# Attention step reordered in a vision transformer tower, and the keys' gates added inside the product that spreads the running maxima

### What is the reference?

```python
x_inner = x @ W_up
x_mlstm, z = jnp.split(x_inner, 2, axis=-1)
...
ig = (if_in @ W_ig + b_ig).transpose(0, 2, 1)[..., None]
fg = (if_in @ W_fg + b_fg).transpose(0, 2, 1)[..., None]
log_f = jax.nn.log_sigmoid(fg)
lfc = ...                                  # running sum of log_f
lfm = lfc - jnp.swapaxes(lfc, -2, -1)      # -inf above the diagonal
logD = lfm + jnp.swapaxes(ig, -2, -1)
mD = jnp.max(logD, axis=-1, keepdims=True)
Dmat = jnp.exp(logD - mD)
C = jnp.einsum('bnsd,bntd->bnst', qh, kh) * DH ** (-0.5) * Dmat
norm = jnp.maximum(jnp.abs(C.sum(-1, keepdims=True)), jnp.exp(-mD))
h = jnp.einsum('bnst,bntd->bnsd', C / (norm + 1e-06), vh)
```

### What does the change do?

The decay is built with one more product per tile, whose stationary operand holds the negated gates of the keys in two parts and whose moving operand is the selection matrix of all four heads; one exponential of 304 columns follows in place of four of 76. The stages are put in another order on three engines, and the preparation of the merged gate weights goes to the end of the first step, with the turned up-projection made by products with a rounded identity. Left out below are the renumbered waits on `s_prep` and the staging of weights in other buffers.

```diff
@@ -83,6 +83,7 @@
...
+        ident_r = sb("ident_r", [128, 128], f32r)
...
         top_parts = sb("top_parts", [AT, R], f32r)
...
@@ -482,11 +485,14 @@
                 def silu_z_of(f, k):
                     act.wait_ge(s_up_mm, 2 * KI * f.n + KI + k + 1)
                     wait(act, s_hst, KI * (f.n - 1))
-                    last = act.activation(silu_z[:, f.p, k, :], fb[k % 2][:, 0:GT], ACT.Silu)
-                    if k == 2:
-                        wait(act, s_gm, 2 * f.n - 1)
-                        last = copy(g_parts[:], fb[0][0:R, GT:GT + 4 * NH * NT])
-                    last.then_inc(s_sz, 1)
+                    if k == 2 and f.n > 0:
+                        mixed_gates(f, fb[0])
+                    act.activation(silu_z[:, f.p, k, :], fb[k % 2][:, 0:GT], ACT.Silu).then_inc(s_sz, 1)
+
+                def mixed_gates(f, bank):
+                    act.wait_ge(s_gm_mm, f.n + 1)
+                    wait(act, s_gm, 2 * f.n - 1)
+                    copy(g_parts[:], bank[0:R, GT:GT + 4 * NH * NT]).then_inc(s_gp, 1)
@@ -530,10 +536,8 @@
                 def decay(a, j):
 
                     act.wait_ge(s_b_mm, NT * a.n + j + 1)
-                    for h in range(NH):
-                        g = NH * j + h
-                        act.activation(cw[:, j, h, :], ab[j][0:R, h * R:(h + 1) * R], ACT.Exp,
-                                       bias=a_gate[:, g:g + 1]).then_inc(s_dmat, 1)
+                    act.activation(cw[:, j].rearrange("p h t -> p (h t)"), ab[j][0:R, 0:GT],
+                                   ACT.Exp).then_inc(s_dmat, 1)
@@ -587,12 +591,12 @@
                         c_t_of(a, 1)
                         c_t_of(a, 2)
                         c_t_of(a, 3)
-                    if f: xn_t_of(f)
-                    if a:
+                        if a.n == 0: mixed_gates(a, mb[0])
                         v_of(a, 0)
                         log_f(a)
                         v_of(a, 1)
-                        v_of(a, 2)
+                    if f: xn_t_of(f)
+                    if a: v_of(a, 2)
                     if m: xn2_t_of(m)
@@ -664,6 +668,9 @@
+                    dve.tensor_copy(ident_r[:], ident[:]).then_inc(s_prep, 1)
+
+                def turn_up():
                     for b in range(2):
                         dve.wait_ge(s_prep_mm, 3 + b)
                         dve.tensor_copy(up_t[:, 2 * b:2 * b + 2, :].rearrange("p k d -> p (k d)"),
...
@@ -741,7 +748,7 @@
 
                 def mixed_gates(f):
 
-                    dve.wait_ge(s_sz, KI * f.n + 3)
+                    dve.wait_ge(s_gp, f.n + 1)
@@ -778,14 +785,19 @@
                     dve.wait_ge(s_at_gate_mm, a.n + 1)
                     dve.tensor_tensor_scan(top_gate[:], resets[:], ab[0][0:AT, 0:R], MASKED,
                                            ALU.add, ALU.max).then_inc(s_scan, 1)
+                    dve.tensor_scalar(gate_parts[:], ab[0][0:AT, 0:R], -1.0, None, ALU.mult).then_inc(s_gate_parts, 1)
                     dve.wait_ge(s_scan, a.n + 1)
                     dve.tensor_copy(top_parts[:], top_gate[:]).then_inc(s_parts, 1)
                     dve.wait_ge(s_parts, 2 * a.n + 1)
                     dve.tensor_tensor(top_parts[LOW:, :], top_gate[LOW:, :], top_parts[LOW:, :].bitcast(f32),
                                       ALU.subtract).then_inc(s_parts, 1)
+                    dve.wait_ge(s_gate_parts, 2 * a.n + 1)
+                    dve.scalar_tensor_tensor(gate_parts[LOW:, :], ab[0][LOW:AT, 0:R], -1.0,
+                                             gate_parts[LOW:, :].bitcast(f32), ALU.mult,
+                                             ALU.subtract).then_inc(s_gate_parts, 1)
 
                 def weigh(a, j):
-                    dve.wait_ge(s_dmat, NH * (NT * a.n + j + 1))
+                    dve.wait_ge(s_dmat, NT * a.n + j + 1)
                     dve.tensor_tensor(cw[:, j], c_t[:, j, :, 0:R], cw[:, j], ALU.mult).then_inc(s_cw, 1)
@@ -946,15 +958,17 @@
                     if m: ln2_stats(m)
                     if f:
                         ln1_stats(f)
+                    if a:
+                        if a.n == 0: mixed_gates(a)
+                        gates_of(a)
+                    if f:
                         xn_of(f)
                         if f.n == 0: split_up()
-                    if a: gates_of(a)
                     if m: xn2_of(m)
+                    if a: log_f(a)
                     if f: xn_lo_of(f)
                     if f and f.n == 0: merge_weights()
-                    if a: log_f(a)
                     if m: xn2_lo_of(m)
-                    if f and f.n == 0: mixed_gate_weights()
                     if a: a_of(a)
                     if f: conv_of(f, 0, (1,))
                     if a: top_gates(a)
@@ -983,11 +997,11 @@
                         norm_2(a, 0)
                         head_stats(a, 0)
                         head_var(a, 0)
+                    if m: expert_act(m, 3)
+                    if a:
                         head_stats(a, 1)
                         head_var(a, 1)
                         norm_2(a, 1)
-                    if m: expert_act(m, 3)
-                    if a:
                         head_stats(a, 2)
                         head_var(a, 2)
                         last_channel(a, 0)
@@ -1004,10 +1018,12 @@
                     if m: base_of(m)
                     if final(e, f, a): sort.late_rows(dve)
                     if a: state(a)
-                    if f: mixed_gates(f)
+                    if f and f.n > 0: mixed_gates(f)
                     if e: embed(e)
                     if a: h2_of(a)
                     if f and f.n == 0:
+                        turn_up()
+                        mixed_gate_weights()
                         centre_values()
                         split_shared()
                         put_gate_columns()
@@ -1033,17 +1049,20 @@
-                    pe.wait_ge(s_w_front, 3 * 16)
+
+                def turn_up():
+                    pe.wait_ge(s_prep, 12)
                     for k in range(KI):
                         for c in range(KD):
                             at = (k % 2) * D + c * 128
-                            last = pe.transpose(ab[2 + k // 2][:, at:at + 128],
-                                                up_raw[:, c, k * 128:(k + 1) * 128], ident[:])
+                            for up_w in (up_hi, up_lo):
+                                last = pe.matmul(ab[2 + k // 2][:, at:at + 128], up_w[:, c, k * 128:(k + 1) * 128],
+                                                 ident_r[:], start=(up_w is up_hi), stop=(up_w is up_lo))
                         if k % 2:
                             last.then_inc(s_prep_mm, 1)
...
-                    pe.wait_ge(s_prep, 13)
...
@@ -1130,16 +1149,20 @@
                 def mixed_gates(f):
 
                     if f.n == 0:
-                        pe.wait_ge(s_prep, 15)
-                    pe.wait_ge(s_sz, KI * f.n + 1)
+                        bank = mb[0]
+                        pe.wait_ge(s_prep, 16)
+                    else:
+                        bank = fb[0]
+                        pe.wait_ge(s_sz, KI * f.n + 1)
                     for j in range(NT):
                         tile = slice(j * R, (j + 1) * R)
-                        dst = fb[0][0:R, GT + 16 * j:GT + 16 * (j + 1)]
+                        dst = bank[0:R, GT + 16 * j:GT + 16 * (j + 1)]
                         for c in range(KD):
                             pe.matmul(dst, xn_hi[:, c, tile], g_w[:, c], start=(c == 0), stop=False)
                         for c in range(KD):
-                            pe.matmul(dst[:, 0:2 * NH], xn_lo[:, c, tile], g_w[:, c, 0:2 * NH],
-                                      start=False, stop=(c == KD - 1))
+                            last = pe.matmul(dst[:, 0:2 * NH], xn_lo[:, c, tile], g_w[:, c, 0:2 * NH],
+                                             start=False, stop=(c == KD - 1))
+                    last.then_inc(s_gm_mm, 1)
@@ -1171,14 +1194,17 @@
 
                     if j == 0:
                         pe.wait_ge(s_parts, 2 * a.n + 2)
+                        pe.wait_ge(s_gate_parts, 2 * a.n + 2)
                     if j == NT - 1:
                         pe.wait_ge(s_md, a.n + 1)
                     pe.wait_ge(s_v, NT * a.n + j + 1)
                     pe.matmul(ab[j][0:R, 0:GT], ident_bf[:], mask_bf[:].unsqueeze(1).broadcast_to([R, NH, R]),
                               start=True, stop=False)
                     for h in range(NH):
-                        last = pe.matmul(ab[j][0:R, h * R:(h + 1) * R], pick[:, NH * j + h, :], top_parts[:],
-                                         start=False, stop=(h == NH - 1))
+                        pe.matmul(ab[j][0:R, h * R:(h + 1) * R], pick[:, NH * j + h, :], top_parts[:],
+                                  start=False, stop=False)
+                    last = pe.matmul(ab[j][0:R, 0:GT], gate_parts[:], pick[:, NH * j:NH * j + NH, :],
```

(51 more changed lines are left out.)

### What does the profiler show before the change?

How to read it: one execution, slowest core, us unless ns; L and a number is a source line. 1 busy time by engine, 2 the same in 40 slices (tenths; PEclk the granted TensorE clock), 3 DMA queues, 4 the chain that set the end, 5 groups by cost and what they waited for, 6 DMA issues and landing times. The chain is left out here.

```text
span 777.4 us, 11728 instructions
## 1 busy us (share of the span) xinstructions
PE 677.9 (87%) x4005; PEld 575.1 (74%) x4005; DVE 467.3 (60%) x1528; ACT 391.7 (50%) x856; POOL 228.2 (29%) x249
## 2 busy tenths in 40 slices
PE   4978998998898898898898998876589999999993
PEld 3867877877877877787787886755468888888882
DVE  1353665864765675575577394474557767767671
ACT  1146728527517616725733844621256666666660
POOL 3000110133033043043043034043246665312451
PEclk9587698999999999999999899786979999999998
DMA  8129210020020020012001001014189999899870
GB/s 310 45 55 366 62 47 1 18 79 17 17 78 17 11 79 23 1 43 70 1 26 33 9 18 41 4 41 180 53 310 383 379 376 361 308 385 406 287 278 14
DMA packets 46260, 101.69 MB, mean 131 GB/s; under 512 B 10951, under 2 KB 32245, under 8 KB 41328
## 3 DMA queue, kind: packets, MB, share of 16 engines
q1 hardware_dynamic: 35184, 89.07, 31.8%
q0 software_dynamic: 9488, 8.52, 4.1%
q10 hardware_dynamic: 1520, 3.23, 1.3%
HBM read 80.17 MB, written 23.32 MB: 133 GB/s over the span
## 5 line engine op out<-in xcount | busy, mean ns | idle before, releaser
L404 POOL TENSOR_TENSOR rstd_h<-var_h,minus_half 76x4 f32<-76x4 f32 x32 | 32.4, 1012 | 248.2 <-DVE var_h L835 248.2
L1823 PE MATMUL bank<-w_hi,x_hi 128*128 128x512 f32 x148 | 57.7, 471 | 1.9 <-DVE x_lo L1733 1.9
L1651 POOL DMA_INDIRECT out<-rows,bg x32 | 37.5, 1172 | 70.4 <-DVE rows L1721 63.5
L1059 PE MATMUL bank<-patch,lin_w 128*128 128x288 f32 x192 | 51.3, 421 | 7.7 <-DMA col_t<-cols 7.7
L1059 PEld LDWEIGHTS bank<-patch,lin_w 128*128 128x128 f32 x192 | 37.2, 197 | 17.8 <-POOL v L381 7.7
L448 ACT ACTIVATE att_t<-bank 128x304 f32<-128x304 f32 x16 | 6.8, 424 | 85.5 <-PE bank L1206 84.8
L739 DVE SCALAR_TENSOR_TENSOR y<-xm,conv_t,y 128x296 f32<-128x296 f32 (+2 forms) x96 | 44.2, 512 | 6.5 <-ACT xm L448 6.5
L1823 PE MATMUL bank<-w_lo,x_hi 128*128 128x512 f32 x148 | 47.2, 401 | 0.0
L1823 PE MATMUL bank<-w_hi,x_lo 128*128 128x512 f32 x148 | 47.0, 399 | 0.0
L1265 PE MATMUL bank<-act_t,sd_w 128*128 128x304 f32 x128 | 37.9, 453 | 8.5 <-DVE act_t L934 8.5
L1727 DVE TENSOR_TENSOR w_lo<-wts,w_hi 128x1024 fp32r<-128x1024 f32 x36 | 43.1, 1217 | 0.3 <-ACT w_hi L1774 0.3
(11 more groups left out here) (248 smaller groups left out, 1801.3 us busy)
## 6 DMA issues: line engine op xcount, KB each, us to landing
wts<-w_exp SPq DMA_DIRECT2D x18, 1024.0 KB, 9.6
x_act<-w_exp SPq DMA_DIRECT2D x10, 1024.0 KB, 9.2
silu_z<-w_exp SPq DMA_DIRECT2D x9, 1024.0 KB, 9.3
wts_down<-w_exp SPq DMA_DIRECT2D x18, 512.0 KB, 7.7
patch<-patches SPq DMA_DIRECT2D x8, 864.0 KB, 6.3
down_w<-w_exp SPq DMA_DIRECT2D x10, 512.0 KB, 8.6
lin_w<-w_exp SPq DMA_DIRECT2D x9, 512.0 KB, 8.2
b_zone_dram<-act_t SPq DMA_DIRECT2D x1, 4160.0 KB, 28.1
```

What stands on the lines that cost most here:

```text
L1059: last = pe.matmul(fb[c][:, 0:GS * N], lin_w[:, k, c * 128:(c + 1) * 128], patch[:, k, :], start=(k == 0), stop=(k == KF - 1))
L1651: pool.indirect_dma_start(out, bass.IndirectOffsetOnAxis(ap=rows_at, axis=0), rows[:, k % 4, :], None, bounds_check=T - 1, oob_is_err=Fals ...
L1823: last = pe.matmul(banks[2 + 2 * e + u][:, :], x[:, e, c * SLOT:(c + 1) * SLOT], w[:, e, u, c * I:(c + 1) * I], start=(n == 0), stop=(n == ...
```

### How fast was the old version?

| what | us |
|---|---|
| median time, three runs | 771.79 |
| profiled execution, its own time | 779.17 |
| its span | 777.4 |
| one full step, from the embedding product at 218.44 to the next at 279.89 | 61.45 |
| TensorE busy in the 61 us from 218 | 54.45 |
| VectorE busy in the same 61 us | 38.62 |
| ScalarE busy in the same 61 us | 32.33 |
| from 600 to the end (experts), TensorE busy of 177 | 164.14 |

### What did the forecast say?

TensorE was taken as the bound; 5.9 us less 0.6 gave 5.3 a full step, 4 kept: 20 us over five, 1.5 for each of three thinner steps, less 2, so 22 off, 750 us (738 to 761 in 8 of 10).

### What happened to the run time?

The kernel now needs 2.6% less time.

The changed kernel takes 752.13 us, the median of four runs (751.67 to 754.30), against 772.29 us for the kernel before in the same series (770.18 to 775.91). The ratio is 0.974, with a 95% interval of 0.9698 to 0.9782. The forecast was 750 us.

The account below looks back on a forecast made before the run.

Parts of the forecast that it names:

- its largest term: Full step: sixteen exponentials become four and two head tiles precede the activation wait, removing 2.1 us wait, about 1.6 slow clock.
- faster with 0.89: Whole kernel: chance 0.89 that the change is faster, 0.04 within 0.3%, 0.07 slower.
- its case for TensorE as the bound: Eight-group part: TensorE is busy 54.4 of 61 us a full step; only its work, idle gaps and clock count.
- the term of the exponentials and the activation: Full step: shorter exponentials and two head tiles ahead of the activation wait take away 2.1 us wait, about 1.6 slow clock.
- The heads were read as cover for the wait: Ahead of the gated activation: two heads' tiles now stand before TensorE's 2.09 us wait; 2.1 us of wait taken away.
- The slow clock: After the activation wait: a pair of products takes 0.71 us, otherwise 0.44; about 1.6 us a step taken away.
- The merged exponentials: ScalarE, each full step: sixteen 76-column exponentials, 3.5 us, become four of 304 columns, 1.7 us.
- The added products: TensorE: four 304-column products added per step, about 0.15 us each, costing 0.6 us a step.
- The wait for the rows: TensorE's wait for normalised rows, 15.8 us in all: value products cover it, about 1.2 us a step.
- The prefix sums and maxima: Gate transpose moves behind one more projection, transposed maxima behind the routing product: some 1 us a step.
- The first steps: First step: its rearranged weight preparation costs 2 us.
- the thinner steps: The three steps besides the five full ones: 1.5 us gained in each.

### Why the prediction came out right in its time and not in its reasons

**The main cause.** The 20.2 us come from the order of work on the fixed queues of the engines, and above all from the head of the step: two products of values ahead of the turning of the rows, with VectorE's gate sums and ScalarE's logarithm pulled forward. That order alone, on the kernel before, gave 755.49 us against 769.11. Putting it back in the changed kernel gave 769.37 us where the changed kernel takes 752.13. The whole change without the merged exponential gave 745.20 us. A second piece, the gate transpose one projection later, routing ahead of the decays and the last expert product ahead of the second head's statistics, gave 756.51 us alone. The merged exponential and the later place of the second gate-and-up product, which the forecast took for its largest term, aren't where the gain comes from. The later place costs 8 to 12 us. The merge alone gave no gain that could be measured (ratio 1.0037, 0.9994 to 1.0081), and the 4 to 7 us that the change is slower with it than without are not clear of the noise.

**The forecast of 750 us, faster with 0.89.** It was 2 us off the measured 752.13, and its sign and its case for TensorE as the bound hold: of the 26.6 us between the two profiled executions 18.9 are idle time of TensorE and 7.7 its busy time, which fell by the clock although forty products were added. But terms that were too large and terms that were missing cancelled.

**The step that failed: the term of the exponentials and the activation.** The prediction took away 2.1 us of wait and 1.6 us of slow clock in each full step, 3.7 of its 5.9 us. In the step measured in stages, the one from the fifth projection to the third tile of heads gave 0.7 us (11.95 to 11.29). The wait did vanish, but two things were mis-said:

- The heads were read as cover for the wait, not as cover already in use. In the kernel before they stood between the second gate-and-up product and the ranks, and hid VectorE's emptying of the bank (0.47 us, about 0.7 us there and back). Moved ahead, they left the ranks to wait 0.72 us for it, and the next product 0.61 us for the ranks. With the product put back ahead of the heads the kernel took 740.23 us, 5.8 + 3.7 us of those waits fell to 0.7, and the stage took 9.94 us. So the 2.1 us of wait were there to be had, and the move gave 1.3 of them away again.
- The slow clock was put down to the wait ahead of it. With the exponentials merged in the old order that wait was gone, TensorE was busy 9.86 of 9.95 us, and the granted clock was still 0.83; the kernel took 771.28 us against 769.87. In the changed kernel the stage keeps 0.85, from 0.86.

**The merged exponentials.** The forecast had 3.5 us become 1.7; it became 1.4 us. The Trainium skill, page "ScalarE: Activation LUTs", section "What ACT_TABLE_LOAD costs", gives an activation with a bias by partition about 280 ns plus 0.833 ns a column and one without pointer operands 186 ns plus the same. Estimated from that, 76 columns are 343 ns and 304 are 439 ns; the trace has 343 and 418 ns, so the first agrees and the second is 5% shorter. But TensorE hardly waits for these exponentials once the heads stand ahead of the second gate-and-up product. Without the merge, and otherwise in the new order, the kernel took 745.20 us: the wait for the activation returned in three steps, 3.2 us in all, while the added products went (5.6 us) and some 7 us more of TensorE's busy time with them, by a higher granted clock. Whether the merge pays in the fastest order, with that product ahead of the heads, wasn't run. From the times of the kernel without it, the product would wait there for some 1.4 us, an estimate, which is more than the 0.7 us of added products.

**The added products.** Forecast 0.6 us a step. A decay tile went from 0.64 to 0.81 us from start to start, so 0.7 us a step; right in size.

**The wait for the rows.** Forecast 1.2 us a step; the stage from the scores to the first projection gave 2.4 us (11.20 to 8.77). The wait itself gave 1.0 (1.52 + 0.26 to 0.34 + 0.46 us), and the rest is clock: granted 0.85 before, 1.00 after. The stage ran at full clock in the changed kernel and with this order alone; with the order put back, 24 value products took 4.45 us again, as before. But the wait isn't the whole reason of the slow stretch: with the merge alone, in the old order, one step had the same 1.52 us of wait, and its 24 value products took 2.79 us. The term was put at half of what it gave, since the forecast had no clock in it.

**The prefix sums and maxima.** Forecast some 1 us; the stage from the first to the fifth projection gave 0.8 us after paying 0.7 for the products, so 1.5: 1.1 us of closed waits (0.45, 0.48 and 0.17) account for most of it.

**What was left out of the sum.** The prediction had no term for VectorE's last expert product. Moved ahead of the second head's statistics it closed a wait of TensorE of 0.84 us a step (8.5 to 1.3 us over the span), and the part of the step behind the third tile of heads became 1.1 us shorter.

**The first steps.** The prediction charged 2 us for the rearranged weight preparation. It was 1.7 us quicker: the first products of the next step start at 56.83 us and not at 58.57. The embedding ahead of them comes 6.1 us earlier, the preparation stands behind it, and the wait that follows is as long as before (5.5 against 5.6 us). The next step then gained nothing (39.4 against 38.7 us), for it carries the mixed gates of the first group.

**How the terms cancelled.** Between the profiled executions, 1.7 us were gained up to 58.57 us, 0.7 lost in the next step, 24.0 gained in the five full steps (305.56 to 281.55 us) and 1.5 behind them, 26.6 in all. The forecast had 2 lost, 20 gained, and 4.5 for the thinner steps. The 24.0 are 4.8 us a step where 4 were kept. The two profiled executions are 6.4 us further apart than the medians (26.6 against 20.2), so the true figure is likely smaller. That the sum came within 2 us is in part luck.

**What stays open.** The parts don't add up: 13.6 + 12.6 us, less 8 to 12 for the gate-and-up product and 4 to 7 for the merge, make 7 to 14 us, and 20.2 were measured. The rest may lie in how the two reorderings support each other, in the clock, or in the moved weight preparation, which was not run alone. The order at the head is worth 13.6 us on the kernel before and 17 (by the times) to 20 (by the ratios) in the changed one, which points to the first. What starts and ends the slow stretches of the clock isn't shown, so the share of the gain that is clock has no cause here beyond the order that it came with.

### What carries over to other kernels?

On an engine with a fixed order, a block that is moved to cover one wait uncovers another: before moving it, look in the timeline at what waits it hides where it stands now, and for which emptying of a bank. A merged instruction on an engine off the path that adds a product on the engine that bounds has to be measured in each order: here it closed a wait of 8.3 us in the old order and the time didn't fall, and in the changed order the kernel ran no slower without it. Try the pieces of a reordering one by one, since here the best kernel tried (740.23 us) was the change less one of its moves.

### What did the runs show of the hardware?

The granted TensorE clock changes between 2.4 and 1.2 GHz within a step, and not only behind a wait. Behind 1.52 + 0.27 us of wait 24 value products took 4.45 us, where 24 took 2.79 us in a step that had the same waits and stayed at the high level. A slow stretch also began at 240 us in the changed kernel, when the last wait that its timeline shows was 0.46 us and had ended at 230.87. In such a stretch a pair of 304-column products takes 0.71 us and the next starts 0.51 us later, against 0.44 and 0.28 us. The Trainium skill, page "TensorE: Matmul & The Clock Gate", section "Wait — 56ns, not 53.3ns?", has back-to-back products start N/1.2 ns apart at the slow level and N/2.4 + 2.5 ns at the high one; for 304 columns that is estimated as 253 and 129 ns. The trace has 0.25 us, which agrees, and 0.14 us, which is a little more. What starts a stretch like that at 240 us stays open.

The times spread with the clock. In one execution of the kernel with the merge alone, four full steps of the same products took 58.4 to 62.7 us, at granted clocks of 0.97 to 0.89. The kernel before ran from 763.87 us, at a granted clock of 0.926, to 777.16 us, at 0.910, over 19 runs on one chip. A change of less than 1% in this kernel is thus only to be seen in many runs.
